# Order of the first two pairs' scores, constants of pair 1, and banks of the last two pairs in a graph-attention kernel

### What does this kernel compute?

```python
B, N, F, H, NONGT, dh = 128, 128, 512, 16, 20, 32

def gat(self_feat, cond_adj, label_bias, Wq, bq, Wk, bk, Wout, bout):
    kv = self_feat[:, :NONGT]
    qh = (self_feat @ Wq.T + bq).reshape(B, N, H, dh)
    kh = (kv @ Wk.T + bk).reshape(B, NONGT, H, dh)
    aff = einsum('bnhd,bmhd->bnhm', qh, kh) / sqrt(dh)
    aff = where(cond_adj[:, :, None, :] > 0, aff, -9e15) + label_bias[:, :, None, :]
    w = softmax(aff, axis=-1)
    out_t = einsum('bnhm,bmf->bnhf', w, kv)
    return einsum('bnhf,hgf->bnhg', out_t, Wout) + bout

row_zero = x.sum(-1) == 0
q_exp = where(row_zero[..., None], 0.0, cond[:, None, :])
self_feat = concat([x, q_exp], -1) @ W_self.T + b_self
output = self_feat
for d in range(2):
    A = (adj if d == 0 else swapaxes(adj, 1, 2))[:, :, :NONGT, :]     # 11 labels
    output = output + gat(self_feat, A.sum(-1), A @ w_bias + b_bias, Wq[d], ...)
out = x + relu(output)
```

### What does the change do?

Five edits. In the last half block of the second stage the constants are stored after the third group of value stores, not the fourth. The constants of pair 1 are loaded right behind those of pair 0, ahead of the last three groups of value stores, and not in slot 1 of the main loop. In slots 0 and 1 TensorE does the age-0 scores at the end of the slot, behind the mask's turn, the second round of strips and the flags of the next pair; before, they stood ahead of these. The last pair but one sums batch 0 in bank 3 and turns the weights of batch 1 in banks 0 and 1. The last pair sums in banks 5 and 4 and turns in banks 2 and 7 (batch 0) and 0 and 1 (batch 1), with the waits to match.

```diff
@@ sync_program of keys_and_values
-                if last and m == 3:
+                if last and m == 2:
                     store_constants(n)
@@ window_loop
+    def last_but_one(p):
+        return isinstance(p.k, int) and p.n == PAIRS - 2
+
     def out_bank(p, b):
 
-        return bank[5 - AGES * PAIRS % 2] if closing(p) and b == 0 else OUT
+        if closing(p):
+            return bank[4 + (AGES * PAIRS + 1 - b) % 2]
+        return bank[3] if last_but_one(p) and b == 0 else OUT
 
     def turn_bank(p, b, part):
 
-        return bank[2 * b + part] if closing(p) else TURN
+        if closing(p) and b == 0:
+            return (bank[2], TURN)[part]
+        return bank[part] if (closing(p) or last_but_one(p)) and b == 1 else TURN
@@ first_constants
         sp.wait_ge(v["z_stored"], 16 * 2 * NQ * 2 * v["KBLOCKS"])
-        sp.wait_ge(zc_cleared, 1)
-        load_constants(sp, Pair(0, 0))
+        for n in range(2):
+            sp.wait_ge(zc_cleared, n + 1)
+            load_constants(sp, Pair(0, n))
@@ sync_program, slot
-                if not (isinstance(t.k, int) and t.n == 0):
+                if not (isinstance(t.k, int) and t.n < 2):
                     load_constants(sp, t)
@@ self_features
                 if closing(p):
+                    pe.wait_ge(s_added, AGES * PAIRS - 1 + b)
+                elif last_but_one(p):
                     if b == 0:
-                        pe.wait_ge(s_added, 4 * PAIRS - 1)
+                        pe.wait_ge(gen_taken, gone(Pair(0, PAIRS + AGES - 1)))
                     else:
                         pe.wait_ge(out_taken, n - 1)
@@ turn_weights
-            if closing(p):
+            if closing(p) or last_but_one(p) and b == 1:
                 pe.wait_ge(gen_taken, gone(Pair(0, PAIRS + AGES - 1)))
@@ tensor_program, slot
-            if t.real() and not soft.real():
+            if t.n == 2:
                 scores(t, 0)
             if t.c % 2 == 0 and t.real():
                 turn_mask(t)
...
-            if t.real() and soft.real():
+            if t.real() and t.n != 2:
                 scores(t, 0)
```

### What did one profiled run look like?

One profiled execution on the slowest core, in us unless ns is written; L12 is line 12 of the kernel. 1 busy time (PEld: TensorE's weight loads), 2 busy tenths in 40 slices (PEclk: granted clock), 3 DMA queues, 4 the chain that ended last, 5 costly groups with the idle time before them and its releaser, 6 DMA issues.

```text
span 1786.3 us, 44644 instructions
## 1 busy us (share of the span) xinstructions
PE 1750.2 (98%) x14424; PEld 1586.4 (89%) x14424; DVE 1111.3 (62%) x1811; ACT 943.8 (53%) x1645; POOL 799.2 (45%) x718
## 2 busy tenths in 40 slices
PE   8899999979999999999999999999999999999997
PEld 5799999968889998899888889988899988998896
DVE  2566766766666666666666666666666666666633
ACT  2344444435555555555555555555555555555543
POOL 0455554314444444444444444444444444444444
PEclk9999999989999999999999999999999999999999
DMA  6133333565556474656555555565556456565422
GB/s 202 47 89 90 89 101 104 146 141 143 154 151 187 137 192 135 179 153 174 146 164 155 156 154 156 155 162 155 164 156 177 139 173 175 147 174 155 123 83 94
DMA packets 291516, 258.07 MB, mean 144 GB/s; under 512 B 105968, under 2 KB 221936, under 8 KB 291312
## 3 DMA queue, kind: packets, MB, share of 16 engines
q1 hardware_dynamic: 277920, 244.97, 49.5%
q10 hardware_dynamic: 13392, 10.51, 1.8%
HBM read 199.25 MB, written 56.10 MB: 143 GB/s over the span
## 4 chain that ended last, share of the span: by engine, by line
PE 95%; SPq 1%; DMA 1%; ACT 1%; DVE 1%; issue 1%; POOL 0%; ACTq 0%; DVEq 0%; POOLq 0%
PE bank L1798 31%; PE bank L1817 21%; PE low_banks L978 10%; PE low_banks L1772 10%; PE bank L1840 9%; PE bank L978 5%; PE bank L1832 4%; PE bank L1792 2%; PE bank L488 2%; SPq L672 1%; PE bank L1847 1%; PE low_banks L464 1%; DMA stage<-in_L_cond_Wq 0%; PE bank L504 0%; DMA zc<-z_dram 0%
## 5 line engine op out<-in xcount | busy, mean ns | idle before, releaser
L1798 PE MATMUL bank<-kx,xt_main 128*128 128x160 f32 x4096 | 603.7, 301 | 0.0
L1798 PEld LDWEIGHTS bank<-kx,xt_main 128*128 128x128 f32 x4096 | 579.2, 192 | 3.1
L1696 ACT ACTIVATE wtt<-bank 128x384 f32<-128x384 f32 x252 | 109.2, 433 | 522.5 <-PE bank L1832 522.4
L1637 POOL TENSOR_TENSOR res<-res,xk 128x512 f32<-128x512 f32 x126 | 161.1, 1279 | 416.7 <-ACT res L1676 416.7
L1517 DVE TENSOR_TENSOR sc<-bank,masks 128x320 f32<-128x320 f32 x256 | 125.9, 492 | 323.5 <-PE bank L1798 323.5
L1683 ACT ACTIVATE kx<-low_banks 128x1920 f32<-128x1920 f32 (+1 forms) x193 | 305.2, 1582 | 27.1 <-PE low_banks L1772 27.0
L1619 POOL TENSOR_TENSOR sc<-sc,mx 128x640 f32<-128x640 f32 x128 | 160.3, 1273 | 303.0 <-DVE mx L1529 303.0
L1817 PE MATMUL bank<-ws_h,xh_main 128*128 128x512 f32 x512 | 220.8, 431 | 3.5 <-DVE res L1550 3.5
L1817 PE MATMUL bank<-ws_h,xl_main 128*128 128x512 f32 x512 | 203.5, 397 | 0.0
L1772 PE MATMUL low_banks<-key_tile,a_rows 32*128 32x160 f32 (+3 forms) x4288 | 198.3, 312 | 4.8 <-DMA key_tile<-k_dram 3.0
L1817 PE MATMUL bank<-ws_l,xh_main 128*128 128x512 f32 x512 | 201.7, 394 | 0.0
(11 more groups left out here) (150 smaller groups left out, 2920.2 us busy)
## 6 DMA issues: line engine op xcount, KB each, us to landing
rows_main<-in_x SPq DMA_DIRECT2D x256, 128.0 KB, 3.8
xs<-in_x SPq DMA_DIRECT2D x64, 512.0 KB, 4.9
xk<-in_x SPq DMA_DIRECT2D x64, 512.0 KB, 4.0
res<-c_dram SPq DMA_DIRECT2D x64, 512.0 KB, 5.7
out<-res SPq DMA_DIRECT2D x128, 256.0 KB, 3.3
adj<-in_mask_BxSxSx_ik SPq DMA_DIRECT2D x32, 440.0 KB, 5.4
adj<-in_mask_BxSxSx_ik SPq DMA_DIRECT2D x128, 110.0 KB
vbd<-v_dram SPq DMA_DIRECT2D x768, 10.0 KB
```

What stands on the lines that cost most here:

```text
L1637: pool.tensor_tensor(res[:, p.par, b, :], res[:, p.par, b, :], xk[:, p.par, b, :], ALU.add).then_inc(res_ready, 1)
L1798: mm = nc.tensor.matmul(dst, xt[:, j, p.ring + b, :], kx[:, t.par, :, 2 * j:2 * j + 2, w * NG:w * NG + NG] .rearrange("p r c m -> p c r m" ...
```

### How long did it take before?

| | us |
|---|---|
| median of 3 runs | 1788.64 |
| lowest to highest | 1787.53 to 1791.92 |
| the profiled execution | 1788.13 |
| its span | 1786.3 |
| TensorE matmul busy | 1750.2 (98%) |
| VectorE, ScalarE, GpSimd busy | 1111.3, 943.8, 799.2 |
| granted TensorE clock, mean | 0.993 |
| share of TensorE in the chain that ended last | 95% |

### What happened to the run time?

Change in run time: -0.28%.

| us | before | after |
|---|---|---|
| median of 9 runs | 1787.53 | 1782.39 |
| lowest to highest | 1785.11 to 1791.92 | 1781.16 to 1783.98 |
| span of the profiled execution | 1786.3 | 1780.8 |
| TensorE busy | 1750.2 | 1749.7 |

The ratio of after to before is 0.9972, 95% interval 0.9961 to 0.9982: 5.0 us less, 3.2 to 7.0 by the interval. (Ratios and intervals in this document are worked out over all executions and are not quotients of medians, which lie 5.1 us apart here.) TensorE does the same work; what went is idle time. The kernel before, run nine times and not three, had a median 1.1 us lower than the one that the forecast started from.

What follows compares the result with a forecast made beforehand. TensorE was taken to bound the kernel (98% busy in the loop), leaving gains only at the loop's start and end: 1.6 + 2.1 = 3.7 us off 1788.6 gives 1784.9, predicted as 1785.0 us, range 1782.6 to 1787.8.

Steps and rivals of the forecast that it cites:

- the term for the end: Last slots: three of four waits for VectorE's take-out go, 2.6 us, partly given back; 2.1 us kept.
- The base: Time of the kernel before that the forecast started from: 1788.6 us, from which 3.7 us were taken off.
- Nothing in the steady slots changes: Steady slots of the loop: TensorE is 98% busy through the loop, so no gain or loss there.
- The start, 1.6 us: Loop start: pair 1's scores start near 387, not 385.3; next scores near 390.7, not 392.3, as the kx wait goes.
- The key tile 1.3 us later, and a longer wait for it: SyncE's queue at the start: two constant issues (1.33 us) ahead delay the key tile about 1.3 us; its wait grows equally.
- The forecast wait for batch 1's weights: Last slots: last transposes wait for batch 1's weights, written until 1778.5, giving back part of the third removed wait.

### Why the direction was right and the range too high

The forecast was 1785.0 us with a range of 1782.6 to 1787.8, as a gain of 3.7 us on 1788.6: 1.6 at the start of the main loop and 2.1 at its end. The kernel took 1782.39 us, 0.2 under the range, and the gain was 5.0 us (3.2 to 7.0) in the first comparison and 6.1 (3.9 to 8.2) in a second one. The step that failed is the term for the end. It took three waits of TensorE at 2.6 us and gave 0.5 back, because the last transposes would then wait for the last weights; the end became 2.7 us shorter, so on the sum nothing was given back. The base was 1.1 us too high besides, and falls of TensorE's clock stood in no term.

The start is counted here from the first strips (361.23 us of the span before) to the second transposes of slot 3 (419.20), the end from the strips made for slot 66 (1752.03) to the end of the span, and the middle is between them. Eight traces were cut so: before and after, the changed kernel once more, and five kernels with a part of the edits. The steps in turn:

- **Nothing in the steady slots changes. Right within 0.6 us.** In the eight traces the middle took 1332.8 to 1334.3 us. In three of the five with the new order of scores TensorE waited there once more for turned weights, 0.35 to 1.11 us near 980 us, and in none of the three with the old order; the means are 1333.6 and 1333.0 us. Whether this belongs to the change is open.
- **The start, 1.6 us. Right in the order of events; the size lies between 0.9 and 1.7.** The claim was that the 3.4 us wait for the constants gives way to one for the flags of pair 2, that pair 1's scores therefore start later, and that the gain is the 1.7 us wait for kx behind them. So it was: TensorE waited 3.3 us for the flags, the scores began at 386.27 instead of 385.29 us, and the next slot's at 389.43 instead of 392.26. The flags came 25.1 us behind the first strips, and 24.7 to 26.1 in the other kernels with all start edits; 25.8 was forecast. The next slot's scores came 28.5 to 30.3 us behind the first strips in the five traces with the new order (mean 29.5, as forecast), against 31.03 and 30.52 with the start as before. Up to 0.8 us of that was lost again in slot 2, where the clock was low for longer. The whole start took 54.6 to 55.6 us with the new order (mean 55.15) and 57.97 and 55.79 as before (mean 56.9), 1.7 us more on the mean. But the 57.97 hold a fall of the clock in slot 3 that cost 1.6 us and that the 55.79 of the same code lack; without it the difference is 0.9 us.
- **The key tile 1.3 us later, and a longer wait for it. Wrong for the kernel after.** There its load was issued 11.5 us behind the first strips, against 11.7 before, although two more issues of 1.33 us together stood ahead. The twelve issues of value stores in front of it took 4.60 us instead of 5.88. In the kernel before one of them alone took 1.59 us where its neighbours took 0.33; the three other kernels without both start edits have such an issue too (1.17 to 1.79 us), and none of the four with both has one. With the constants moved alone the twelve took 5.98 us and the load did go out 1.4 us later. What makes that one issue long is open. The wait in front of the strips that read the tile did not grow but fell from 2.96 to 1.74 us (0.9 to 2.4 in the five traces with the new order), as pair 0's scores now run right ahead of it.
- **The end, 2.1 us. Too small: 2.7 measured.** The end took 31.57 to 31.60 us in three traces with all end edits, against 34.27 to 34.32 in three with the end as before and the clock high. Four waits were in play, in which TensorE stood until VectorE had taken a finished sum out of the one bank OUT. Three of them went, of 0.85, 0.85 and 0.97 us. (The second was in front of pair 62's batch 1, which stays in OUT; it went since batch 0 no longer fills that bank.) With the first two gone, the last scores began 11.6 us behind the strips made for slot 66 instead of 13.5, and the last weights, GpSimd's `wt`, which follow from them, 23.0 instead of 25.16. These 2.16 us are near the 2.1 that were kept, but the prediction did not work them out, so that nearness is luck. What it left out is the work around the last weights. With both batches of the last pair summed outside OUT, TensorE no longer waited 0.97 us, so batch 0's weights were turned before batch 1's came. The forecast wait for batch 1's weights did come, with 0.93 us, yet only five transposes instead of ten stood behind it: from the start of the last weights to the end of the span it took 8.57 us instead of 9.11. Shift and tail make the 2.7 us. The kernel with the end edits alone took 2.1 us less than before, with an interval from 4.3 less to 0.2 more.
- **The clock was not in the sum at all.** Behind an idle stretch the granted clock sometimes fell from 2.4 to 1.2 GHz with work to be done: 16 matmuls in slot 3 took 3.95 us in the kernel before and 2.33 in the kernel with the end edits alone, behind the same 1.54 us wait. Of eight traces only that one shows a fall there. In the last slots two of five traces that still had the 0.97 us wait showed it (end 35.84 and 33.65 us, some 1.5 us each), and none of the three without that wait. Five and three are few; that fewer waits there also mean fewer such falls is likely and not shown. By the Trainium skill (TensorE: Matmul & The Clock Gate, Part 1: The HAM clock gate) the stretch over which activity is judged is free-running, so that the same kernel shows more or fewer cold matmuls (at the lower clock) from run to run. The two traces of the same start code agree with that, with 3.95 and 2.33 us for the same matmuls.
- **The base.** The 1788.64 us of three runs stood 1.1 us above the median of nine, 1787.53. With single runs from 1782.1 to 1790.9 us for the same kernel before, three of them don't place a median to a microsecond. Of the 2.6 us between forecast and result, 1.1 are this and 0.6 the end; the rest is within what the interval of 3.2 to 7.0 leaves open.

The main cause of the measured outcome is that TensorE's waits in the last two pairs are gone: 2.7 us at full clock, of which 2.16 come by the last weights being made sooner. The new bank of the last pair but one does that: with the last pair put back they were begun at 23.01 us all the same. The second cause is the new place of the scores in slots 0 and 1, 0.9 us at full clock; with it alone, the constants loaded as late as before, the kernel took 2.5 us less (0.7 to 4.3) and its start was as short (54.93 us) as with all edits. The early constants add nothing that a trace shows: with the new order and late constants the scores followed the flags with no wait for zc, and with early constants and the old order the start took 56.15 us, while the kernel took 2.3 us less (0.5 to 4.1), which is not explained. The two causes sum to 3.6 us. The first comparison's interval holds that and the second's, from 3.9, does not. The profiled executions differ by 5.5 us, with 1.6 from the fall of the clock in slot 3; that falls have become rarer would fill the gap, but is not shown.

Open too is why the start edits alone took only 0.7 us off (from 2.5 less to 0.9 more) where the order alone took 2.5 off (0.7 to 4.3): the intervals overlap, and 0.9 us lies in both, but the runs do not show more than that. Start edits and end edits alone, 0.7 and 2.1 us, also sum to less than the 5.0 and 6.1 us of the whole; with intervals of about 2 us on each side, that is no proof that they help each other.

### What carries over to other kernels?

When a wait goes, look for what the engine will wait for next, and price the work that can be put into that time: here a 3.4 us wait for a load was replaced by a 3.3 us wait for flags, and the gain was only what the reordered work behind it saved. At the end of a kernel, follow the last input of the last matmuls: what is off its path still counts, if it must be finished before that input can be used. For changes of some 0.3%, set falls of the clock apart before averaging; compare stretches of the traces cut at the same instructions, more than one execution of each kernel, and take the base from more than three runs.

### What did the runs show of the hardware?

The granted clock fell to its lower level behind waits as short as 0.97 and 1.54 us in some executions and not in others of the same code, and one such fall cost 1.5 to 1.6 us. The wait of 0.97 us was not the only one there: others of 0.6 to 1.3 us stood in the 4 us before it. In the kernel before the 3 us behind 406 us had a granted clock of 0.55; with the end edits alone the same matmuls, begun at 403.94 us, ran at 1.00 (403 to 407 us: busy time, granted clock, DMA share, GB/s):

```profile
403.00:407.00 4.00, 3.31 (x24) 1.00 0.48 136
```

The stages ahead of the loop, the same instructions up to the last stores, varied from 358.83 to 362.40 us over the eight traces, and from 360.93 to 362.40 between two executions of the changed kernel. The first spread is more than any single part of this change is worth.
